# A convolution and four FastKAN layers in one launch: the second stage with features on partitions in four quadrants, 32x32 matmul tiles, and a basis from three gaussians and five products

**Profiler page.** One profiled execution on the slowest core, in us unless ns is written; L12 is line 12 of the kernel. 1 busy time (PEld: TensorE's weight loads), 2 busy tenths in 40 slices (PEclk: granted clock), 3 DMA queues, 4 the chain that ended last, 5 costly groups with the idle time before them and its releaser, 6 DMA issues.

```text
span 21207.5 us, 410546 instructions
## 1 busy us (share of the span) xinstructions
PE 18535.3 (87%) x144842; PEld 12357.5 (58%) x144842; DVE 18219.4 (86%) x25997; ACT 17781.6 (84%) x23553; POOL 701.8 (3%) x1160
## 2 busy tenths in 40 slices
PE   6665989999989989898989899999889898989898
PEld 2333666666666666666666666666666666666665
DVE  3445989898989899998999898989898999999997
ACT  4555888888888888888888888888888888888888
POOL 3332000000000000000000000000000000000000
PEclk8888999999999999999999999999999999999999
DMA  6552010100001010101010101000010101010100
GB/s 161 163 161 80 19 25 19 25 21 23 22 22 25 19 25 19 25 19 25 19 25 19 25 19 25 21 23 23 21 25 19 25 19 25 19 25 19 25 19 23
DMA packets 365963, 719.01 MB, mean 34 GB/s; under 512 B 124561, under 2 KB 124946, under 8 KB 364306
## 3 DMA queue, kind: packets, MB, share of 16 engines
q1 hardware_dynamic: 307090, 559.80, 11.2%
q0 software_dynamic: 57344, 134.33, 1.7%
HBM read 425.32 MB, written 268.44 MB: 33 GB/s over the span
## 4 chain that ended last, share of the span: by engine, by line
DVE 55%; issue 23%; PE 12%; DVEq 1%; ACT 1%; ACTq 0%; DMA 0%; SPq 0%
DVE ex L1131 15%; PE ps_ex L1317 6%; DVE var L911 4%; DVE cb L1003 4%; PE ps_u L1337 3%; DVE vd L1011 2%; DVE nwt L974 2%; DVE nwt L976 2%; DVE rs L978 2%; DVE mu L916 2%; DVE var L913 2%; DVE res L1143 2%; DVE cb L921 2%; PE ps_sil L1281 2%; DVE cb L995 1%
## 5 line engine op out<-in xcount | busy, mean ns | idle before, releaser
L1317 PEld LDWEIGHTS ps_ex<-ident,ex 128*128 128x128 f32 x65536 | 8388.6, 195 | 6116.6 <-issue 4650.6
L1317 PE MATMUL ps_ex<-ident,ex 128*128 128x128 f32 x65536 | 9520.8, 290 | 1438.9 <-DVE ex L1131 551.3
L813 ACT ACTIVATE basis<-ps_ex 128x1024 f32<-128x1024 f32 x8192 | 8546.0, 1043 | 2002.7 <-PE ps_ex L1317 1991.2
L1337 PE MATMUL ps_u<-basis,wcols 128*32 128x512 f32 x32768 | 4364.9, 605 | 0.3 <-ACT basis L813 0.3
L1131 DVE SCALAR_TENSOR_TENSOR ex<-va 128x512 f32<-128x512 f32 x1536 | 965.3, 683 | 1268.9 <-PE ps_ex L1317 1268.9
L790 ACT ACTIVATE ex<-vz 128x512 f32<-128x512 f32 x2560 | 1543.2, 657 | 15.4 <-DVE vz L1007 15.4
L790 ACT ACTIVATE ex<-va 128x512 f32<-128x512 f32 x2560 | 1546.3, 660 | 0.0
L790 ACT ACTIVATE ex<-vd 128x512 f32<-128x512 f32 x2560 | 1535.5, 653 | 0.0
L790 ACT ACTIVATE ex<-ve 128x512 f32<-128x512 f32 x2560 | 1503.6, 632 | 0.0
L428 PE MATMUL pc<-X,gband 32*32 32x512 f32 x24320 | 1142.0, 685 | 291.8 <-DVE Y L353 209.4
L1349 PE MATMUL ps_back<-ident,usb 128*128 128x128 f32 x6144 | 929.7, 274 | 445.4 <-DVE zt L1159 437.4
(11 more groups left out here) (130 smaller groups left out, 23049.9 us busy)
## 6 DMA issues: line engine op xcount, KB each, us to landing
la<-y SPq DMA_DIRECT2D x512, 256.0 KB, 3.9
res<-y SPq DMA_DIRECT2D x1024, 128.0 KB, 3.1
result<-res SPq DMA_DIRECT2D x1024, 128.0 KB, 2.6
y<-Y POOLq DMA_DIRECT2D x768, 112.0 KB, 5.8
X<-x SPq DMA_DIRECT2D x128, 576.0 KB
X<-x SPq DMA_DIRECT2D x128, 512.0 KB
y<-Y POOLq DMA_DIRECT2D x256, 168.0 KB, 6.8
rscal<-gn SPq DMA_DIRECT2D x1024, 0.1 KB, 3.1
```

What stands on the lines that cost most here:

```text
L813: A(basis[w.q % 2][:, 1024 * g:1024 * g + 1024], ps_ex[:, g % 2, :], ACT.Exp, scale=-1.0).then_inc(basis_ready, 1)
L1317: last = nc.tensor.transpose(ps_ex[:, g % 2, at:at + 128], src, ident[:, :])
L1337: last = nc.tensor.matmul(ps_u[w.q % 2][32 * g:32 * g + 32, :], w_half(w.name, h), basis[w.q % 2][:, at:at + 512], start=False, stop=(h == ...
```

**Timings so far.**

| | before |
|---|---|
| median of 3 runs | 21213.69 us (21211.22 to 21214.11) |
| profiled execution, its own time | 21209.17 us |
| span of the profile | 21207.5 us |
| TensorE matmul (PE) busy | 18535.3 us, 87% |
| VectorE (DVE) busy | 18219.4 us, 86% |
| ScalarE (ACT) busy | 17781.6 us, 84% |
| GpSimd (POOL) busy | 701.8 us, 3% |
| data moved | 719.01 MB, mean 34 GB/s |
| granted TensorE clock, share of full speed | 0.954 |

**Computes.**

```python
def _fastkan(x, ln_g, ln_b, ws, wb, bb):
    ln = _layernorm(x, ln_g, ln_b)
    basis = jnp.exp(-((ln[..., None] - GRID) / DENOM) ** 2)   # GRID: 8 points, -2 to 2; DENOM = 4/7
    flat = basis.reshape(*basis.shape[:-2], -1)
    return flat @ ws.T + jax.nn.silu(x) @ wb.T + bb
# wins: 8x8 windows of pixels, 32 channels = 16 pairs (c, S=2)
y = _layernorm(wins, pn_g, pn_b)
a = _fastkan(y, regrouped: 16 features = one column of 8 rows x S,    k1)
d = _fastkan(y, regrouped: 16 features = one row of 8 columns x S,    k2)
e = _fastkan(y, 32 features = the channels,                           k3)
z = a + d + e
z = _fastkan(z, 32 features = the channels,                           k4)
out = z + wins
# whole: x = x + conv5x5(gn(x)); x = x + block(gn(x))
```

**Patch.** Stage one stays. Stage two is replaced whole. The 32 features (two groups of 16 for the layers a and d) lie on partitions, four times over, each quadrant with its own pixels. Means are subtracted, variances summed and their roots spread by 32x32 matmuls: a call of `tiles` issues 16 of them of 512 columns, one for each quadrant of rows and of columns. ScalarE makes three of the eight gaussians (`square`, `power`) and the ratio of neighbours exp(2u); VectorE makes the other five as products of a gaussian and the ratio, with constants folded into the weights. SiLU and logarithm are ScalarE functions now (before: tanh and Newton steps on VectorE). All eight basis matmuls, the SiLU one and the sums over layers accumulate in one PSUM tensor of four banks, `acc`; statistics go through the other four, `ln`. Layers a and d get their layout by a store of y to DRAM and loads of it back, and their results return in the same way; d has 32x32 block transposes on VectorE beside that. A period does a and d of tile t, z of tile t-1 and e of tile t, and normalises tiles t+1 and t+2 between.

```diff
--- before.py
+++ after.py
@@ phase 2, all of it replaced @@
...
+    acc = ctx.enter_context(nc.psum_tensor("acc", [P, 4, 512], F32))
+    ln = ctx.enter_context(nc.psum_tensor("ln", [P, 4, 512], F32))
...
+    def periods(eng, body):
+        body(-1, False, False, True, True)
+        body(0, False, True, True, True)
+        with eng.Fori(1, NT - 2) as t:
+            body(t, True, True, True, True)
+        body(NT - 2, True, True, True, False)
+        body(NT - 1, True, True, False, False)
+        body(NT, True, False, False, False)
...
+        def body(t, prev, cur, nxt, nxt2):
+            if prev:
+                gate(o_stored, 128 * (t - 1))
+                load_rows(image(t - 1), fo, gr, xr_loaded)
+            if cur:
+                gate(ao_ready, t + 1)
+                store_a()
+            if nxt:
+                gate(y_ready, t + 2)
+                if cur:
+                    gate(se_loaded, 128 * (t + 1))
+                store_y()
+                if nxt2:
+                    load_rows(image(t + 2), xt, gs, x_loaded)
+                if cur:
+                    gate(a_stored, 64 * (t + 1))
+                gate(y_stored, 128 * (t + 2))
+                load_ya()
+                load_sa()
+                gate(ad_used, t)
+                load_yd0()
+            if cur:
+                if prev:
+                    gate(moved["z"], t)
+                gate(a_stored, 64 * (t + 1))
+                load_pixels(ad_a, asc, ad_a_loaded)
+                gate(do_ready, 4 * (t + 1))
+                store_d()
+                gate(d_stored, 32 * (t + 1))
+                load_pixels(ad_d, dsc, ad_d_loaded)
+            if prev:
+                gate(o_ready, t)
+                store_result(t - 1)
+            if nxt:
+                if cur:
+                    gate(ad_used, t + 1)
+                load_pixels(sil["e"], ysc, se_loaded)
...
+        def kan(name, t, between):
+            n = seq(name, t)
+            src = u[name]
+            def square(i):
+                wait(act, basis_used, 8 * (n - 1) + 3 * i + 1)
+                wait(act, prod_ready, 5 * (n - 1) + 2 * i + 1)
+                A(anchor[i][:, :], src[:, :], ACT.Square, bias=shift[:, 4 * IDX[name] + i:4 * IDX[name] + i + 1]).then_inc(exponent_ready, 1)
+            def power(i):
+                act.wait_ge(exponent_ready, 3 * n + {0: 1, 1: 2, 2: 3}[i])
+                A(anchor[i][:, :], anchor[i][:, :], ACT.Exp, scale=-1.0).then_inc(anchor_ready, 1)
+            act.wait_ge(u_ready[name], t + 1)
+            square(0)
+            wait(act, prod_ready, 5 * n if name == "e" and known(t) and t == 0 else 5 * (n - 1))
+            A(ratio[name][:, :], src[:, :], ACT.Exp, scale=2.0, bias=shift[:, 4 * IDX[name] + 3:4 * IDX[name] + 4]).then_inc(ratio_ready, 1)
+            power(0)
+            between(0)
+            square(1)
+            between(1)
+            power(1)
+            between(2)
+            square(2)
+            between(3)
+            power(2)
+            between(4)
...
+        def root(name, t):
+            act.wait_ge(var_ready[name], t + 1)
+            A(rstd[name][:, :], ln[:, 0, 0:256], ACT.Ln, bias=eps[:, 0:1]).then_inc(logged[name], 1)
+            act.wait_ge(logged[name], t + 1)
+            A(rstd[name][:, :], rstd[name][:, :], ACT.Exp, scale=-0.5).then_inc(rstd_ready[name], 1)
+        def silu(name, src, t):
+            if name in "dz" and (not known(t) or t >= 1):
+                act.wait_ge(basis_used, used(name, t - 1))
+            A(sil[name][:, :], src, ACT.Silu).then_inc(s_ready[name], 1)
+        def flat():
...
+        def kan_a(t, prev):
+            def between(k):
+                if k == 0:
+                    square_of("e", t)
+                if k == 1:
+                    root("e", t)
+                if k == 2 and prev:
+                    square_of("z", t - 1)
+                if k == 3 and prev:
+                    root("z", t - 1)
+            kan("a", t, between)
...
+        def kan_d(t, nxt):
+            def between(k):
+                if k == 1 and nxt:
+                    square_of("a", t + 1)
+                if k == 2 and nxt:
+                    root("a", t + 1)
+            kan("d", t, between)
...
+        def silus(t, prev, cur):
+            if cur:
+                act.wait_ge(flipped["d"], t + 1)
+                silu("d", flat(), t)
+                act.wait_ge(sa_loaded, 64 * (t + 1))
+                silu("a", sil["a"][:, :], t)
+                act.wait_ge(se_loaded, 128 * (t + 1))
+                silu("e", sil["e"][:, :], t)
+            if prev:
+                act.wait_ge(flipped["z"], t)
+                silu("z", flat(), t - 1)
...
+        def apply(name, t):
+            dve.wait_ge(spread[name], t + 1)
+            if name == "p":
+                TT(xt[:, :], xt[:, :], flat(), ALU.mult).then_inc(u_ready["p"], 1)
+                return
+            dve.wait_ge(squared[name], t + 1)
+            STT(out=u[name][:, :], in0=u[name][:, :], scalar=gain[:, IDX[name]:IDX[name] + 1], in1=flat(), op0=ALU.mult,
+                op1=ALU.mult).then_inc(u_ready[name], 1)
...
+        def evacuate_y(t):
+            dve.wait_ge(y_summed, t + 1)
+            wait(dve, y_stored, 128 * t)
+            TS(y[:, :], flat(), part("bp"), None, ALU.add).then_inc(y_ready, 1)
+        def transpose_yd(t):
+            dve.wait_ge(yd0_loaded, 32 * (t + 1))
+            wait(dve, s_ready["d"], t)
+            for r in range(2):
+                nc.vector.transpose(yd[:, 1024 * r:1024 * r + 1024],
+                                    view(yd0, 1024 * r, [[16, 32], [512, 2], [1, 16]])).then_inc(yd_ready, 1)
...
+        def products(name, t, between):
+            n = seq(name, t)
+            e = ratio[name]
+            plan = ((anchor[0], 1, 0, 6 - 8), (None, 1, 1, 8 - 8), (anchor[1], 2, 2, 5 - 8), (None, 2, 0, 2), (anchor[2], 3, 1, 3))
+            dve.wait_ge(ratio_ready, n + 1)
+            for p, (src, ready, slot, free) in enumerate(plan):
+                if src is None:
+                    dve.wait_ge(prod_ready, 5 * n + p)
+                    src = prod[plan[p - 1][2]]
+                else:
+                    dve.wait_ge(anchor_ready, 3 * n + ready)
+                wait(dve, basis_used, 8 * n + free)
+                STT(out=prod[slot][:, :], in0=e[:, :], scalar=RATIO_MAX, in1=src[:, :], op0=ALU.min,
+                    op1=ALU.mult).then_inc(prod_ready, 1)
+                between(p)
...
+        def phase_a(t, prev, nxt):
+            def between(k):
+                if k == 1:
+                    apply("e", t)
+                if k == 3 and prev:
+                    apply("z", t - 1)
+            products("a", t, between)
+            evacuate_a(t)
+        def phase_d(t, prev, nxt):
+            def between(k):
+                if k == 1 and nxt:
+                    move("a", t + 1)
+                    transpose_yd(t + 1)
+                if k == 3 and nxt:
+                    apply("a", t + 1)
+                if k == 3 and prev:
+                    residual_weights(t - 1)
+            products("d", t, between)
...
+        def tiles(dst, weights, src, start=True, stop=True):
+            for q in range(4):
+                for j in range(4):
+                    ins = MM(dst[32 * j:32 * j + 32, q, :], weights[32 * q:32 * q + 32, :],
+                             src[32 * q:32 * q + 32, 512 * j:512 * j + 512], start=start, stop=stop, skip_group_check=True)
+            return ins
...
+        def kan(name, t, between):
+            n = seq(name, t)
+            w = WEIGHTS[name]
+            for k in range(NB):
+                if k in (0, 3, 6):
+                    gate(anchor_ready, 3 * n + k // 3 + 1)
+                    src = anchor[k // 3]
                 else:
+                    p = (1, 2, 4, 5, 7).index(k)
+                    gate(prod_ready, 5 * n + p + 1)
+                    src = prod[p % 3]
+                tiles(acc, w[:, 32 * k:32 * k + 32], src, start=False, stop=(k == NB - 1)).then_inc(basis_used, 1)
...
+        def phase_a(t, prev, nxt):
+            base("a", t)
+            def between(k):
+                if k == 0:
+                    variance("e", t)
+                if k == 2:
+                    spread_out("e", t)
+                if k == 3 and prev:
+                    variance("z", t - 1)
+                if k == 5 and prev:
+                    spread_out("z", t - 1)
...
+        def body(t, prev, cur, nxt, nxt2):
+            if not known(t) or t <= NT - 2:
+                last[0] = (u_ready["p"], t + 2)
+            if cur:
+                gate(yd_ready, 2 * (t + 1))
+                flip("d", yd, t)
+                centre_of("e", t)
+            if nxt:
+                sum_y(t + 1)
+            if prev:
+                gate(z_ready, t)
+                flip("z", z, t - 1)
+                centre_of("z", t - 1)
+            if cur:
...
```

(363 more changed lines are left out.)

803 lines of the change are left out of this document (192 added, 611 removed).

**Outcome.** Change in run time: +12.0%.

The kernel after takes 23741.85 us (median of 4 runs, 23732.49 to 23808.24): 1.1199 times before, 95% interval 1.1178 to 1.1219, and above the predicted range. Spread over the 128 tiles, the extra 2528 us are 20 us a tile: stage two goes from 150 to about 170 us.

A forecast was written before the change was run, and what follows sets the result against it. It took compute to bound stage two before, and afterwards the order of steps, with no engine full. A period summed to 138 to 143 us, taken as 136; 128 x 136 + 2000 = 19400 us, range 17400 to 21300.

The forecast's parts named there:

- the price of a call: TensorE in stage two: a call of 16 matmuls costs about 0.6 us, its 48 calls some 30 to 50 us a tile.
- it no longer bounds: TensorE, 90% busy before, would stop bounding stage two, at some 30 to 50 us a tile even at a lower clock.
- The order of the steps: Stage two: no engine is full, so the order sets the time; the traced period sums to 138 to 143 us a tile.
- start to the first gaussians: Start of a period: chain flip, SiLU d, centre, move e, y, flip, SiLU z and first gaussians take about 21 us.
- The further cut to 136 us: Of the summed 138 to 143 us a tile, 136 was taken, since transfers may overlap more.
- The way through DRAM: Layer d waits for y, stored behind the end of a: ya after 19 us, yd0 at 28, 4.4 us per 1 MB transfer.
- Table loads: ScalarE: about 12 table loads of 1.28 us a tile, since logarithm, exponential and SiLU alternate.
- ScalarE's busy time: 37 ScalarE passes, 66 to 71 us, plus table loads make 81 to 87 us a tile.
- The prediction's way to a slower kernel: Table switches drain ScalarE and matmuls run at low clock, 1.4 us more per load: 155 us a tile, 21850 us; slower 0.12.
- What the change removed: Stage two loses reductions, Newton steps and transposes; VectorE falls to about 80 us a tile, ScalarE to 81 to 87.

**Why the prediction was wrong.**

- **Outcome.** Forecast were 19400 us (17400 to 21300) and faster; measured were 23742 us against 21214, 1.12 times as long. The main cause: the float32 matmul calls, 16 tiles of 32x32 and 512 columns, take 1.15 to 2.02 us each and stand in series with ScalarE's and VectorE's passes. With every matmul of stage two read as bf16 and nothing else changed, a call took 0.66 us and the kernel 20110 us: 28.4 us less a tile, more than the 20 us a tile by which the change is slower than before.
- **The step that failed: the price of a call.** The prediction took 0.6 us for a call of 16 matmuls from stage one's timeline, where 128 matmul records take 4.65 us, and so 30 to 50 us a tile. But a float32 matmul leaves two records: stage two's code has 968 matmuls a tile, and the trace has about 1940 records a tile (56544 in 5000 us, at 171.4 us a tile); a call of 16 shows as x32. With bf16 operands it has about 970. So the same row says 1.16 us a call; the granted clock was 1.00 there, and at that clock stage two's calls took 1.15 us. At a clock of 0.50, as after the waits at the start of a period, it takes 2.02 us. TensorE was busy 96 us of a tile. The prediction concluded "it no longer bounds" from busy time. TensorE is not full, at 56%, but it has 30% of the chain that ended last, some 51 of 170 us.
- **The order of the steps was right, in size by some luck.** The prediction argued that no engine would be full and summed a period of 138 to 143 us from its order of steps, with calls of 0.6 us. With bf16 operands, 0.66 us a call, the period is 142.3 us. By stretch, the forecast, this kernel and the changed kernel as it stands: start to the first gaussians 21, 24 and 29 us; layer a 24, 25 and 31; d 50, 46 and 49; z 27, 26 and 31; e 20, 21 and 31. A start forecast 3 us too short and a d forecast 4 us too long cancel. The further cut to 136 us, "since transfers may overlap more", was not borne out. In e three calls stand ahead of the first basis matmul, and that stretch lost 9.0 us with bf16.
- **The way through DRAM: right in size.** Forecast were 19 us from the end of a until y is back in the layout of layer a, and 28 until it is back for layer d; they took 21.7 and 29.2. Storing y ahead of the end of a instead of behind it made the kernel 857 us faster (6.7 us a tile). It is a real loss, but not the one that decides.
- **Table loads: counted right.** There are 12 loads of ScalarE's function tables a tile, at 1.283 us, as forecast; ScalarE's busy time, 89 us a tile, is 2 us above its range. The Trainium skill (ScalarE: Activation LUTs, "What ACT_TABLE_LOAD costs") gives about 1283 ns and about 1380 ns of drain besides. The first figure agrees; of the second nothing is seen here: a load begins at 12086.22, 0.02 us after the pass before it ends, and the next pass begins 0.01 us after the load. With logarithm and SiLU replaced by functions that need no load, the kernel gained 479 us, 3.7 of the loads' 15.4 us a tile.
- **The prediction's way to a slower kernel.** It named a drain at each table switch and a low clock, 155 us a tile. The drain is not seen. The low clock is, and it is part of the price of a call (2.02 us against 1.15). How much of the loss it makes isn't shown: with unused matmuls in TensorE's long gaps the mean clock rose from 0.71 to 0.81 and the kernel gained only 102 us net. A full clock was not needed for the forecast: the kernel with bf16 operands ran stage two at 0.50 throughout.
- **What the change removed came true.** VectorE fell from 91 to 48% busy and ScalarE from 87 to 52% in the same window. The work saved became waits. By the code, one accumulator of four banks and one area of four for statistics put the steps into one line; no run changed that split, so this part is argued, not shown. What is shown is that shortenings at three places add up, as they do on a single chain. With bf16 operands, y stored early and no table loads all at once the kernel took 17988 us, 45.0 us less a tile where the three apart gave 38.8, and still 125.6 us a tile against 82 us of VectorE's work.

**What to carry to other kernels.**

Fix what one record of a profile is before counting with it: hold the count of records against the count of instructions in the code (here two records a float32 matmul). When a change takes work from every engine and leaves none full, sum the chain and not the busy times, and price each short matmul call on it from a row at the clock that the engine has after a wait. Here float32 instead of bf16 operands cost 28 us a tile, more than the whole change lost.

**What the runs showed of the hardware.**

- Sixteen 32x32 matmuls of 512 columns, issued after a wait, took 2.02 us in float32 at a granted clock of 0.50, 1.15 us at 1.00, and 0.66 us as bf16 with 4-byte steps at 0.50. The Trainium skill (TensorE: Matmul & The Clock Gate, "Measured speedup vs the span model") puts the span of a 4x4 packing at 660 ns, which agrees with the bf16 calls; float32 took 1.7 to 3 times that.
- A float32 matmul left two records in the profile and a bf16 one a single record (32 and 16 for a call of 16).
- Ten unused calls ahead of the wait for y left the records of the next call at 1055 ns in the mean, with 6.9 us idle in between (199.5 us over 29 waits); fourteen, with 1.4 us idle in between (36.2 us over 26), left them at 658 ns.
